# A look-up and interaction network on one core: one feature looked up for more samples, ids made ready on another engine, second layer with samples as rows and the last layer as a VectorE sum

## What was changed

The diff does these things.

- `LATE` goes from 2 to 1: feature 6 is looked up for all 512 samples, feature 19 is gathered for chunk 0 in a batch with three others. There are 61 gathers and 16 batches; the places of the turns in `steps` move with it.
- Start: on VectorE `ident16` and `row_no_wide` now stand ahead of the casts of the ids. The ids as floats (`ids_f`) are made by one ScalarE instruction in place of four on VectorE. Feature 26's ids are broadcast twice, to two PSUM banks, so that `hot` and `id_row` are made from different ones.
- The second layer has the samples as rows: 4 matmuls of 256 columns per chunk in place of 8 of 128. The bias is put in PSUM beforehand (by ScalarE, in the last chunk by a matmul). The last layer is one VectorE instruction per chunk, `dot`: maximum with 0, times `w3`, and summed; VectorE then turns the sums to rows, and four stores write them. The TensorE steps `last` are gone.

```diff
-LATE = 2
+LATE = 1
-TURNS_AFTER = (0, 1, 1, 0, 1, 2, 0, 1, 1, 0)
+TURNS_AFTER = (0, 1, 1, 0, 1, 1, 0, 1, 1, 0, 1)
...
-    chunk_batches = [whole_gather + [sorted(one_hot[NO - LATE:])] * (c < PART_FROM) for c in range(CH)]
+    chunk_batches = [whole_gather[:-1] + [whole_gather[-1] + sorted(one_hot[NO - LATE:]) * (c < PART_FROM)] for c in range(CH)]
...
-        n0, n1 = NO - 2, NO - 1
-        steps += [("look", n0, 0, 4)]
+        n1 = NO - 1
+        steps += [("look", n1, 0, 2), ("gram", 0, 0), ("look", n1, 2, 4), ("gram", 0, 1)]
         turns(1)
-        steps += [("gram", 0, 0), ("look", n0, 4, vq[n0]), ("gram", 0, 1)]
-        turns(1)
-        steps += [("look", n1, 0, 2), ("gram", 0, 2), ("look", n1, 2, 4), ("gram", 0, 3), ("products", 0, 0), ("compact", 0, 0),
-                  ("look", n1, 4, vq[n1])]
-        steps += [("zt", 0, 0)]
+        steps += [("gram", 0, 2), ("look", n1, 4, 6), ("gram", 0, 3), ("products", 0, 0), ("compact", 0, 0), ("look", n1, 6, vq[n1])]
+        steps += [("bias", 0), ("zt", 0, 0)]
         turns(1)
...
-        steps += [("zt", 1, 0), ("last", 0), ("first", 1, units[0:2], all_tiles), ("gram", 2, 0), ("first", 1, units[2:3], all_tiles),
+        steps += [("zt", 1, 0), ("dot", 0), ("bias", 1), ("first", 1, units[0:2], all_tiles), ("gram", 2, 0), ("first", 1, units[2:3], all_tiles),
...
-        steps += [("zt", 2, 0), ("last", 1), ("first", 2, units, all_tiles)]
+        steps += [("zt", 2, 0)]
         turns(1)
+        steps += [("dot", 1), ("bias", 2), ("first", 2, units, all_tiles)]
         turns(1)
...
-        steps += [("products", 3, 0), ("products", 3, 1), ("compact", 3, 0), ("second", 2, 1), ("zt", 3, 0), ("last", 2),
-                  ("first", 3, units[:2], all_tiles[:1]), ("compact", 3, 1), ("zt", 3, 1),
+        steps += [("products", 3, 0), ("products", 3, 1), ("compact", 3, 0), ("second", 2, 1), ("zt", 3, 0), ("bias", 3),
+                  ("first", 3, units[:2], all_tiles[:1]), ("compact", 3, 1), ("zt", 3, 1), ("dot", 2),
                   ("first", 3, units[2:], all_tiles[:1]), ("first", 3, units, all_tiles[1:]),
-                  ("second", 3, 0), ("second", 3, 1), ("last", 3)]
+                  ("second", 3, 0), ("second", 3, 1), ("dot", 3)]
...
+            for c in range(CH):
+                sp.wait_ge(y_ready, 1 + c // (CH - 1))
+                sp.dma_start(y[c * P:(c + 1) * P, :].rearrange("(k i) o -> k (i o)", i=Q), y_rows[c:P:Q, c // (CH - 1), :]).then_inc(y_out, 16)
...
+                    for again in range(2 - n):
+                        if again:
+                            pe.wait_ge(init_done, 2)
+                            out = first_copy
+                        for c in range(CH):
+                            last = pe.matmul(out[:, c * P:(c + 1) * P], ids16[:, c, n:n + 1].to_broadcast([P, P]), ident16[:],
+                                             start=True, stop=True)
+                        last.then_inc(bcast_done, 1)
...
+            def second_bias(r):
+                if r < len(ranges) - 1:
+                    return
+                pe.wait_ge(acc_read, number["first", r - 1, M1 - 1] + 1)
+                pe.matmul(second_sum(r), ones[:], b2[0:1, :], start=True, stop=False, skip_group_check=True)
+
+            def second_layer(r, i):
                 b0, bn = ranges[r]
+                if i == 0 and r < len(ranges) - 1:
+                    pe.wait_ge(bias_ready, r + 1)
+                for m in range(M1 // 2 * i, M1 // 2 * (i + 1)):
+                    pe.wait_ge(acc_read, number["first", r, m] + 1)
+                    last = pe.matmul(second_sum(r), h1[:, m, b0:bn], w2[:, m, :], start=False, stop=(m == M1 - 1),
+                                     skip_group_check=True)
...
+            def dot(r):
+                dve.wait_ge(sum_done, r + 1)
+                if r == len(ranges) - 1:
+                    dve.wait_ge(y_ready, 1)
+                dve.scalar_tensor_tensor(h2[:, r, :], second_sum(r), 0.0, w3[:], ALU.max, ALU.mult, accum_out=y_sb[:, r:r + 1]
+                                         ).then_inc(dot_done, 1)
+                if r >= len(ranges) - 2:
+                    dve.wait_ge(dot_done, r + 1)
+                    dve.transpose(y_rows[:, r // (len(ranges) - 1), :], y_sb[:]).then_inc(y_ready, 1)
...
             dve.memset(ps_gram[:], 0.0).then_inc(init_done, 1)
+            dve.wait_ge(cst_in, 16)
+            dve.tensor_copy(ident16[:], ident).then_inc(ident16_ready, 1)
+            for j in range(VQ_MAX // IW):
+                dve.tensor_scalar(row_no_wide[:, j:j + 1], row_no[:, 0:1], float(VQ_MAX) / VQ, float(IW * j), ALU.mult, ALU.add
+                                  ).then_inc(wide_rows, 1)
             dve.wait_ge(ids_in, 16)
             for n in range(DIRECT):
                 f = one_hot[n]
...
             def copy_id_row(n):
-                act.wait_ge(bcast_done, n + 1)
-                if n == 0:
-                    act.wait_ge(hot_ready, IW)
+                act.wait_ge(bcast_done, n + 2)
+                bank = first_copy if n == 0 else id_bank(n)
...
+            def second_bias(r):
+                if r == len(ranges) - 1:
+                    return
+                if r == 0:
+                    act.wait_ge(w_in, weight_count)
+                if r > 0:
+                    act.wait_ge(dot_done, r)
+                copy(second_sum(r), b2[:]).then_inc(bias_ready, 1)
...
+            some = ids_f.rearrange("p c (r f) -> p c r f", f=Q)[:, :, :, 0:NF]
+            act.activation(some, ids_sb.rearrange("p c (o f) -> p c o f", o=1).to_broadcast([P, CH, NQ, NF]), ACT.Relu,
+                           bias=exact[:], scale=-1.0).then_inc(ids_f_ready, 1)
```

More of the change, by code:

```diff
@@ L136, in build @@
         ids_sb = sb("ids_sb", [P, CH, NF], ids.dtype)
-        ids_f = sb("ids_f", [P, CH, (NQ - 1) * Q + NF])
+        ids_f = sb("ids_f", [P, CH, NQ * Q])
+        exact = sb("exact", [P, 1])
         ids_t = sb("ids_t", [(NQ - 1) * Q + NF, B], F16)
@@ L154, in build @@
         w2 = sb("w2", [P, M1, N2])
-        w3 = sb("w3", [P, M2])
+        w3 = sb("w3", [P, N2])
         b1 = sb("b1", [P, M1])
-        b2 = sb("b2", [P, M2])
+        ones = sb("ones", [1, P])
+        b2 = sb("b2", [P, N2])
         h1 = sb("h1", [P, M1, B])
-        h2 = sb("h2", [P, M2, B])
-        y_row = sb("y_row", [1, B])
+        h2 = sb("h2", [P, CH, N2])
+        y_sb = sb("y_sb", [P, Q])
+        y_rows = sb("y_rows", [P, 2, Q])
         ps_emb = psum("ps_emb", [P, 2, BANK])
@@ L166, in build @@
         ps_acc = psum("ps_acc", [P, 2, BANK])
+        first_copy = ps_gram[:, 1, :]
         id_banks = (ps_z[:], ps_bc[:], ps_gram[:, 0, :], ps_gram[:, 1, :])
@@ L194, in build @@
         y_out = sem("y_out")
+        bias_ready = sem("bias_ready")
+        sum_done = sem("sum_done")
+        dot_done = sem("dot_done")
+        y_ready = sem("y_ready")
         w1_zero = sem("w1_zero")
@@ L199, in build @@
         ident16_ready = sem("ident16_ready")
+        ids_f_zero = sem("ids_f_zero")
         ids_f_ready = sem("ids_f_ready")
@@ L296, in build @@
         for what, *which in steps:
-            if what in ("second", "last"):
-                numbered.append((what, *which))
-            elif what == "look" and which[2] == vq[which[0]]:
+            if what == "look" and which[2] == vq[which[0]]:
                 numbered.append(("look", which[0]))
@@ L338, in _ @@
                 sp.dma_start(w2[:, m, :], w_top2[m * P:(m + 1) * P, :]).then_inc(w_in, 16)
-            with nc.allow_non_contiguous_dma(reason="biases and last weights, one value per partition"):
+            with nc.allow_non_contiguous_dma(reason="first biases, one value per partition"):
                 sp.dma_start(b1[:], b_top1.rearrange("(m p) -> p m", p=P)).then_inc(w_in, 16)
[L341 to L345, removed]
+            sp.dma_start(b2[:], b_top2.rearrange("(o n) -> o n", o=1).to_broadcast([P, N2])).then_inc(w_in, 16)
+            sp.dma_start(w3[:], w_top3.rearrange("n o -> o n").to_broadcast([P, N2])).then_inc(w_in, 16)
+            for c in range(CH):
+                sp.wait_ge(y_ready, 1 + c // (CH - 1))
+                sp.dma_start(y[c * P:(c + 1) * P, :].rearrange("(k i) o -> k (i o)", i=Q), y_rows[c:P:Q, c // (CH - 1), :]).then_inc(y_out, 16)
+            sp.wait_ge(y_out, 16 * CH)
         @block.gpsimd
@@ L378, in first_sum, with second_sum @@
             return (ps_emb, ps_gram)[m // 2][:, m % 2, 0:n]
+        def second_sum(r):
+            return (ps_bc[:] if r < len(ranges) - 1 else ps_acc[:, 0, :])[:, 0:N2]
         @block.tensor
@@ L389, in turn_ids @@
                 pe.wait_ge(cst_in, 16)
-                pe.wait_ge(ids_f_ready, NQ)
+                pe.wait_ge(ids_f_ready, 1)
                 for c in range(CH):
-                    last = pe.transpose(ps_emb[0:(NQ - 1) * Q + NF, 1, c * P:(c + 1) * P], ids_f[:, c, :], ident)
```

(56 more changed lines are left out.)

## The program it belongs to

```python
e = jnp.stack([tbl_0[ids[:, 0]], ..., tbl_26[ids[:, 26]]], axis=1)      # 512 x 27 x 128
dot = jnp.einsum('bnd,bmd->bnm', e, e)                                 # 512 x 27 x 27
z = dot.reshape(512, 729)[:, idx]                                      # idx: the 351 pairs i < j
h = jnp.concatenate([z, dense_ctx], axis=1)                            # 512 x 367
h = jnp.maximum(h @ W_top1 + b_top1, 0.0)                              # 512 x 512
h = jnp.maximum(h @ W_top2 + b_top2, 0.0)                              # 512 x 256
y = h @ W_top3                                                         # 512 x 1
```

## Where the time went without the edit

| what | value |
|---|---|
| time, median of 3 runs | 102.42 us (102.4 to 102.52) |
| the profiled execution, its own time | 102.77 us |
| its span in the profile | 100.9 us |
| granted TensorE clock | 1.00 of full speed in the whole span |
| busy: PE, DVE, ACT, POOL | 95.2, 63.2, 60.0, 63.8 us |
| 9.7 to 50 us (40.3 us): PE and DVE busy | 40.26 and 40.08 us |
| 50 to 61 us (11 us): PE and DVE busy | 10.99 and 6.07 us |
| gathers: number, distance between starts late in the span | 62, 1.25 us |
| start of the last gather; issue to landing of the late ones | 83.77 us; 2.6 to 3.5 us |
| use of its rows: two batches of transposes on PE (x7) | start 86.54 us, last at 87.2 us |
| issue of the store of the outputs | 99.33 us |
| chain that ended last | PE 85%, DVE 8%, DMA 3%, ACT 2%, issue 1% |

### Profiler output for the unedited kernel

One profiled execution on the slowest core, in us unless ns is written; L12 is line 12 of the kernel. 1 busy time (PEld: TensorE's weight loads), 2 busy tenths in 40 slices (PEclk: granted clock), 3 DMA queues, 4 the chain that ended last, 5 costly groups with the idle time before them and its releaser, 6 DMA issues.

```text
span 100.9 us, 3578 instructions
## 1 busy us (share of the span) xinstructions
PE 95.2 (94%) x1520; PEld 79.6 (79%) x1520; DVE 63.2 (63%) x135; ACT 60.0 (59%) x118; POOL 63.8 (63%) x67
## 2 busy tenths in 40 slices
PE   6797999999999999999999999998999979998991
PEld 6684688888778888868998798887789858996980
DVE  4579999999999999999995072203700092208100
ACT  5249896998896997999745028211624333514251
POOL 6477778777777777778787777777777774000000
PEclk9999999999999999999999999999999999999999
DMA  2799759884785787954576511222222222000000
GB/s 47 242 272 193 232 117 255 203 245 112 203 239 93 229 244 148 258 139 103 139 208 157 101 52 44 57 63 57 59 50 60 59 55 59 7 0 6 0 0 1
DMA packets 7605, 12.13 MB, mean 120 GB/s; under 512 B 3840, under 2 KB 4480, under 8 KB 7590
## 3 DMA queue, kind: packets, MB, share of 16 engines
q1 hardware_dynamic: 5462, 7.77, 28.5%
q0 software_dynamic: 1984, 4.07, 17.5%
q10 hardware_dynamic: 144, 0.07, 0.3%
HBM read 11.90 MB, written 0.00 MB: 118 GB/s over the span
## 4 chain that ended last, share of the span: by engine, by line
PE 85%; DVE 8%; DMA 3%; ACT 2%; issue 1%; ACTq 0%
PE ps_acc L422 42%; PE ps_gram L477 12%; PE ps_acc L507 9%; PE ps_emb L458 7%; PE ps_acc L521 6%; DMA ids_sb<-in_ids 3%; PE ps_acc L532 2%; DVE z L607 2%; PE ps_emb L507 2%; PE ps_z L491 2%; DVE hot L592 1%; DVE hot L579 1%; PE ps_gram L507 1%; DVE zc L370 1%; ACT id_row L662 1%
## 5 line engine op out<-in xcount | busy, mean ns | idle before, releaser
L356 POOL DMA_INDIRECT emb<-in_tbl,ids_sb x62 | 62.2, 1003 | 20.4 <-issue 18.6
L422 PE MATMUL ps_acc<-hot,hi 125*128 125x512 f32 (+1 forms) x100 | 39.6, 398 | 0.7 <-DVE hot L592 0.7
L422 PE MATMUL ps_acc<-hot,lo 125*128 125x512 f32 (+1 forms) x100 | 38.0, 382 | 0.0
L592 DVE TENSOR_SCALAR hot<-id_row,cst 125x1024 fp32r<-125x1024 f32 x39 | 27.7, 766 | 0.8 <-ACT id_row L662 0.8
L422 PEld LDWEIGHTS ps_acc<-hot,hi 125*128 125x128 f32 x100 | 19.0, 190 | 4.7 <-DVE hot L592 0.9
L422 PEld LDWEIGHTS ps_acc<-hot,lo 125*128 125x128 f32 x100 | 18.9, 190 | 3.1 <-DVE lo L564 0.2
L646 ACT ACTIVATE emb_t<-ps_acc 128x512 f32<-128x512 f32 (+1 forms) x12 | 14.3, 1193 | 7.4 <-PE ps_acc L422 7.4
L607 DVE STREAM_TRANSPOSE z<-ps_gram 128x832 f32<-128x832 f32 (+2 forms) x5 | 4.4, 875 | 18.9 <-PE ps_gram L477 18.9
L564 DVE TENSOR_TENSOR lo<-table,hi 125x1024 fp32r<-125x1024 f32 (+2 forms) x14 | 15.3, 1094 | 0.0
L646 ACT ACTIVATE hi<-table 125x1024 fp32r<-125x1024 f32 (+2 forms) x14 | 13.8, 989 | 1.9 <-DMA table<-in_tbl 1.8
L477 PE MATMUL ps_gram<-emb_t 128*27 128x27 f32 x1024 | 12.6, 192 | 0.0
(11 more groups left out here) (51 smaller groups left out, 66.4 us busy)
## 6 DMA issues: line engine op xcount, KB each, us to landing
table<-in_tbl SPq DMA_DIRECT2D x8, 448.0 KB
table<-in_tbl SPq DMA_DIRECT2D x2, 560.0 KB
emb<-in_tbl,ids_sb POOLq DMA_INDIRECT x62, 3.7
table<-in_tbl SPq DMA_DIRECT2D x4, 224.0 KB
w<-in_W_top SPq DMA_DIRECT2D x4, 128.0 KB
table<-in_tbl SPq DMA_DIRECT2D x8, 52.0 KB
table<-in_tbl SPq DMA_DIRECT2D x2, 65.0 KB
table<-in_tbl SPq DMA_DIRECT2D x4, 26.0 KB
```

The lines of the kernel that those rows point to most:

```text
L356: pool.indirect_dma_start(emb[:, t % ES, s, :], None, tables[f], bass.IndirectOffsetOnAxis(ap=index, axis=0)).then_inc(rows_in[t], 16)
L422: return pe.matmul(ps_acc[:, n % 2, b0:B], part[0:VP, n % PR, q, :], hot[0:VP, slot(n, q), q % IW, b0:B], start=(q == 0 and part is hi), s ...
L592: dve.tensor_scalar(hot[0:VP, slot(n, q0), k0:k1, b0:B], id_row[0:VP, n % IR, k0:k1, b0:B], row, None, ALU.is_equal).then_inc(hot_ready, 1)
```

## A guess before measuring

TensorE was taken to bound the kernel from 9.7 us to the end, so only its work, the start and the tail count: -0.8 + 0.9 - 0.1 - 0.7 - 0.55 = -1.25 us, giving 101.2 us, range 100.4 to 102.0.

## Timing with the edit

New time over old: 1.027, so slower.

The kernel became slower: 105.19 us (median of 4 runs, 104.73 to 106.29) against 102.41 us (102.37 to 102.52); the ratio is 1.027, 95% interval 1.022 to 1.032. Runs more than 1.5% above the fastest of the same kernel are left out of the ratios; with the look-up part undone these are five of ten runs, so that its median (102.8 us) and its ratio (0.993) do not match.

The account below looks back on a forecast made before the run.

Parts of the forecast that it names:

- The price of the look-up: Look-up of feature 6: twenty matmuls at 0.228 us in place of 0.19 or less, +0.9 us; one transpose less, -0.1 us.
- The start: Before 9.7 us: second PSUM bank and floats made on ScalarE end VectorE's 0.62 us idle, beginning 0.2 us shorter; together -0.8 us.
- The last layers: TensorE's last-layer work, 0.53 us each, goes: gains 0.2 us in chunk 0, 0.5 in chunk 1, none in chunk 2; -0.7 us.
- the tail: After the last matmul: ReLU, last matmul and copy go, a sum of about 0.4 and transpose of about 0.1 come; -0.55 us.
- The other side named: VectorE hands over feature 6's wider comparisons late, small instructions delay the casts so the start gains nothing: 102.7 us; slower, chance 0.08.

## Afterwards

### Why the prediction was wrong

The prediction was 101.2 us, a gain of 1.25 us; the kernel lost 2.8 us. The main cause is the look-up of feature 6 for the first 128 samples, through the order that it forces on that chunk. With that part undone and all else of the change kept, the kernel took 0.993 of the time before (0.988 to 0.998; 1.002 by the median of all ten runs), with it 1.027 (1.022 to 1.032). Alone in the old kernel the part took 1.012 of the time before; the rest of its price is a wait of TensorE for its own instructions that it met only together with the rest of the change.

- **The price of the look-up, the step that failed.** It was put at +0.9 us, the wider matmuls, less 0.1 us for a transpose. The matmuls were sized well: with the wider work done in the old order the stretch from the look-up of the tenth table to the first turn of the products of chunk 0 (the first 128 samples) grew by 0.89 us (16.34 against 15.45 us, on two chips). But in the change the stretch grew by 3.55 us (18.94 against 15.39 us). The pair products of chunk 0 now need the result for feature 6. They can begin only when its table is through and copied, at 54.71 us and not at 50.71 us, and only one table's matmuls, not parts of two, are left to put between their four pieces and behind them. With the look-up part alone in the old kernel this cost 1.86 us in the stretch (17.25 against 15.39 us), so some 1.0 us beside the wider matmuls: TensorE waited 0.23 us for the copy of feature 6 and 0.64 us for VectorE's ordering of the products, which twelve matmuls had covered before and eight did not. In the whole change the same two waits were 0.22 and 0.61 us.
- **TensorE waited for its instructions, a term that the sum did not have.** The other 1.7 us of the stretch (18.94 - 17.25) are mostly one idle time of 1.56 us, at the start of which the data of the next matmul had been ready for 4 us. In fourteen such waits, in eight profiles, TensorE went on 1.2 to 1.6 us after a 16 KB load of its instructions had landed. A gram piece is 128 instructions in 0.7 to 1.0 us; that less work between the pieces makes such a wait more likely is argued and not shown, as the look-up part alone had the same order and no long wait. That the waits hang on more than the matmuls is shown by two kinds of run. Moving TensorE's stream against the blocks, with no matmul changed, took the changed kernel to 110.57 us (with more padding to branch over late in the stream). Adding two unused loads of weights behind the old ones took the kernel with the look-up part alone from 1.012 to 1.022 of the time before. The change adds two such loads, 128 KB each, just then; sending them 14 us earlier came with a wait of 0.81 us in place of 1.40 us on one chip, and did not end it. How much of the rest is the position of the stream stays open.
- **The start, -0.8 us forecast.** In the profiled execution it gave 0.1 us. Five profiles of kernels with the new start, on other chips, reach the tenth table at 44.1 to 44.3 us, three with the old start at 44.6 to 44.8 us: some 0.5 us. (A sixth with the new start had the function table loaded early.) A step was missed: the first activation now stands behind separate waits for the ids, and the load of ScalarE's function table, 1.28 us, which had run at 1.19 us, came behind them at 3.24 us. Loaded early again, the tenth table came 0.36 us earlier. The profiled executions of before and after show only 0.1 us because each had a slow start of its own. In before the ids landed at 3.64 us, where the three others with the old start have 3.1 to 3.2 us; in after the first look-up matmuls came 0.43 us apart until 9.6 us and only then 0.23, which lost more, about 1 us.
- **The last layers, -0.7 us forecast, and the tail, -0.55 us.** Together they gave 0.50 us, and the last layers only 0.08 us of it (37.44 against 37.52 us from the first turn of chunk 0's products to the end of the last matmul). The last layer's matmuls had filled TensorE's waits for VectorE, which was taken into account for only some of them: now TensorE waits 0.8 us for the turned products (two waits, none before). Its waits for their ordering are 1.7 us against 1.0, of which the 0.61 us above are the look-up's. The tail behind the last matmul went from 1.13 to 0.71 us, as forecast but for 0.13 us: the sum took 0.44 us and the small transpose 0.21 us, not 0.1.
- **The store, not in the sum at all.** From the last result to the end of the span it is 1.94 us against 1.59: four stores of 512 bytes, the last from four partitions, in place of one of 2 KB. That gives back 0.35 of the tail's 0.42 us. The other profiles agree: 1.9 to 2.0 us with the four stores, 1.6 us with the one.
- **The other side named was another.** It was that VectorE would hand over the wider comparisons late, and that small instructions would delay the casts of the ids. TensorE waited 0.7 us for the 0/1 matrices before, and no such wait is listed in after; the casts began 0.2 us behind the landing of the ids in after, and 0.03 us in before, which is little beside the 3.55 us of the stretch.

### What to carry to other kernels

A row of matmuls is worth more than its own time when it stands between pieces that need another engine: before making an input of the critical stage come from later work, count what is left to put between the pieces and behind them. An idle time with releaser "issue" on an engine whose data are ready should be laid beside the loads of its instructions in the trace; if one landed 1.2 to 1.6 us before the end, position of the stream, padding and other loads of that moment matter, and the same kernel can change by several us with no matmul changed. Look also where a function-table load falls when the first activation of a kernel is moved.

### What the runs showed of the hardware

- A wait for instructions ends 1.2 to 1.6 us after the last 16 KB load has landed, the load itself taking 0.9 to 1.4 us, in all fourteen cases.
- Idle times of TensorE of 1.18 and, 2.4 us later, 1.98 us were followed by a granted clock of 0.5 (1.2 GHz) for 3.4 us, and the layer behind them took 4.54 us in place of 3.14: a late block of instructions costs more than its wait.
- In the profiled run of after weight loads took 0.33 us and look-up matmuls followed each other every 0.43 us from 7.9 to 9.6 us, then 0.19 and 0.23 us. The trace's record of the granted clock, 1.00, begins only at 9.68 us in this run, where the spacing changes; the 1.00 that the profile gives for the time before is no record. In seven other profiles the record begins between 4.8 and 7.4 us, and the same weight loads take 0.29 to 0.34 us where they come ahead of it and 0.19 us behind it (in before it begins at 7.39 us; the load at 7.12 us took 0.32 us, the next one, at 8.31 us, 0.19 us). So TensorE ran at the lower of its two levels until 9.68 us, as worked out from these rows; why it rose so late in this run is open. It makes 1 us of difference between executions of the same start.
